# Sum over i in the attention block: one GpSimd addition and four identity matmuls per tile half, and nine experts' weights loaded later

**Trace summary.** One profiled execution on the slowest core, in us unless ns is written; L12 is line 12 of the kernel. 1 busy time (PEld: TensorE's weight loads), 2 busy tenths in 40 slices (PEclk: granted clock), 3 DMA queues, 4 the chain that ended last, 5 costly groups with the idle time before them and its releaser, 6 DMA issues.

```text
span 453.3 us, 6725 instructions
## 1 busy us (share of the span) xinstructions
PE 347.7 (77%) x1792; PEld 264.5 (58%) x1792; DVE 273.7 (60%) x889; ACT 126.1 (28%) x345; POOL 304.9 (67%) x380
## 2 busy tenths in 40 slices
PE   1878687586666379973999999999999999999100
PEld 0767586475565255532786776787666677876100
DVE  5999989989999986992333433343323234433144
ACT  2143012122222326761232333323223323233000
POOL 7599698887387113575577777777777878887510
PEclk9989989889969868996999999999999999999755
DMA  8999910000000000001599999998999987555579
GB/s 281 391 386 362 355 60 12 12 16 13 27 12 14 13 25 14 27 25 49 140 234 238 259 256 251 252 241 226 254 231 251 242 235 168 81 87 72 72 212 341
DMA packets 42324, 72.94 MB, mean 161 GB/s; under 512 B 4912, under 2 KB 31024, under 8 KB 42160
## 3 DMA queue, kind: packets, MB, share of 16 engines
q1 hardware_dynamic: 30000, 55.21, 36.4%
q0 software_dynamic: 12288, 17.31, 21.7%
HBM read 55.19 MB, written 17.31 MB: 160 GB/s over the span
## 4 chain that ended last, share of the span: by engine, by line
PE 40%; DVE 19%; DMA 16%; POOL 12%; issue 11%; ACT 1%; SPq 1%; DVEq 0%; POOLq 0%; ACTq 0%
DMA routed_sum<-prod,slot_token 11%; PE bank L1186 11%; POOL kv L381 5%; PE bank L1079 5%; DVE prod L531 5%; PE bank L1097 4%; PE bank L1205 4%; PE bank L1207 4%; DVE o L543 3%; PE bank L1171 2%; DMA qT<-token_rows,slot_token 2%; POOL prod L397 2%; DVE rank_hot L639 2%; PE bank L1007 2%; POOL routed_sum L478 2%
## 5 line engine op out<-in xcount | busy, mean ns | idle before, releaser
L478 POOL DMA_INDIRECT routed_sum<-prod,slot_token x64 | 101.4, 1585 | 36.8 <-issue 11.2
L1186 PE MATMUL bank<-w_sb,xn 128*128 128x352 f32 x256 | 87.9, 467 | 0.3 <-ACT xn L948 0.3
L465 POOL DMA_INDIRECT qT<-token_rows,slot_token x64 | 67.9, 1060 | 22.9 <-issue 15.8
L381 POOL TENSOR_TENSOR kv<-kT 128x256 f32<-128x256 f32 (+1 forms) x128 | 61.8, 512 | 11.0 <-PE bank L1009 11.0
L1007 PE MATMUL bank<-kv,T 128*128 128x192 f32 x128 | 38.5, 385 | 38.7 <-DVE prod L531 22.4
L1186 PEld LDWEIGHTS bank<-w_sb,xn 128*128 128x128 f32 x256 | 49.4, 194 | 28.8 <-issue 13.2
L781 DVE TENSOR_SCALAR prod<-bank,gate 128x256 f32<-128x256 f32 x64 | 30.9, 483 | 56.5 <-PE bank L1207 32.5
L770 DVE TENSOR_TENSOR he<-ge,bank 128x176 f32<-128x176 f32 x64 | 21.6, 337 | 71.4 <-ACT ge L956 71.4
L956 ACT ACTIVATE ge<-bank 128x176 f32<-128x176 f32 x64 | 20.3, 318 | 132.8 <-PE bank L1186 132.8
L531 DVE TENSOR_TENSOR prod<-bank,qT 128x128 f32<-128x128 f32 (+1 forms) x192 | 51.0, 320 | 3.0 <-POOL o L402 1.8
L1079 PE MATMUL bank<-kT,sw_sb 128*128 128x512 f32 (+1 forms) x96 | 49.7, 621 | 0.9 <-ACT prod L878 0.5
(11 more groups left out here) (117 smaller groups left out, 588.8 us busy)
## 6 DMA issues: line engine op xcount, KB each, us to landing
w_sb<-in_wa SPq DMA_DIRECT2D x64, 480.0 KB, 5.1
routed_sum<-blank SPq DMA_DIRECT2D x2, 2176.0 KB, 19.5
wb_sb<-in_wb SPq DMA_DIRECT2D x64, 48.0 KB, 5.0
token_rows<-rows SPq DMA_DIRECT2D x16, 136.0 KB, 1.7
T<-in_taps SPq DMA_DIRECT2D x4, 512.0 KB, 7.1
T<-routed_sum SPq DMA_DIRECT2D x4, 512.0 KB, 5.4
kT<-routed_sum SPq DMA_DIRECT2D x4, 512.0 KB, 5.6
out<-kT SPq DMA_DIRECT2D x4, 512.0 KB, 4.2
```

Of the source, the lines that this page charges most:

```text
L381: last = pool.tensor_tensor(kv[:, h % KVR, :, part].rearrange("p a (i j) -> p a i j", i=HH2), ki.unsqueeze(3).to_broadcast([P, LB * GB, HH ...
L465: pool.indirect_dma_start(out=xe[:, s, :], out_offset=None, in_=xf_dram, in_offset=bass.IndirectOffsetOnAxis(ap=slot_token[:, e:e + 1], ax ...
L478: pool.indirect_dma_start(out=acc_dram[i], out_offset=bass.IndirectOffsetOnAxis(ap=slot_token[:, e:e + 1], axis=0), in_=ye[:, j % YE_R, :] ...
L1186: last = pe.matmul(HH[j % 2][:, 0:2 * FI], lhsT=xeT[:, j % 2, k, :], rhs=w_sb[:, r, k * 2 * FI:(k + 1) * 2 * FI], start=k == 0, stop=k == 1)
```

**Old kernel.**

- time, median of 3: 452.68 us (452.54 to 453.35)
- the profiled execution: 455.02 us, span 453.3 us
- busy: TensorE, its weight loads: 347.7 us (77%), 264.5 us (58%)
- busy: VectorE, ScalarE, GpSimd: 273.7 us (60%), 126.1 us (28%), 304.9 us (67%)
- chain that ended last: PE, DVE, DMA, POOL, issue: 40%, 19%, 16%, 12%, 11%

**Reference program.**

```python
x = x + attention(ctx, ctx, layernorm(x), kernel, D)
x = x + moe(layernorm(x))

# attention: k, v, q as (B, H, 8, L)
kv = einsum('bhil,bhjl->bijhl', k, v)
y = causal_convolution(kv, kernel) + kv * D
out = einsum('bijhl,bhil->bjhl', y, q)        # product with q, then the sum over i

# moe
scores = softmax(xf @ gate_w.T); gate, idx = top_k(scores, 6)
h = silu(xe @ w1.T) * (xe @ w3.T); ye = h @ w2.T           # xe: up to 128 rows of each expert
out = sum of gate * ye over the 6 + silu(xf @ sw1.T) * (xf @ sw3.T) @ sw2.T
```

**Change tried.** All 64 heads now sum over i in the same way. GpSimd adds the upper half of the i (4 to 7) to the lower half (0 to 3) in one addition and writes the four remaining terms to a new buffer `S`, double by group, whose innermost rows are laid out as (i, head and j). At the end of the group TensorE multiplies each tile's half by the identity, four times for the four i, accumulating in one bank region: this sums over i and transposes at once (32 matmuls a group, where there were eight transposes). VectorE's reductions, GpSimd's second and third addition and the buffer `o` are gone. Sums and additions to X go tile by tile, with two banks in turn. `S` lies in the place of ring slots 7 to 15 of the experts' weights, so only seven experts are loaded at the start and the other nine after the last sum, two behind each row store of a tile. GpSimd's scaling for the second norm moves from head 5 to head 6, and the additions to X of tiles 2 and 3 of a group, with the statistics, from head 3 to head 4.

```diff
...
 FM = 3
 FN = GB * P
 EARLY = 6
+I4 = HD // 2
+FIRST_LOADS = 7
 SPREAD = 56
 
 
...
         xn = sb("xn", [P, GB, L])
         kv = sb("kv", [P, KVR, LB * GB, KV])
         prod = sb("prod", [P, PR, LB * GB, PAIRS])
-        o = sb("o", [P, LB * GB, P])
         st1 = sb("st1", [P, B, 6])
         mv1 = sb("mv1", [P, B, 2])
         ve1 = sb("ve1", [P, B])
...
             kv[:, :, :, :].rearrange("p r a c -> p (r a c)").rearrange("p (m c) -> p m c", c=FN)]
         SILU = T_flat[:, 2 * FM * FN:].rearrange("p (r c) -> p r c", c=FN)
 
+        S = [w_sb[:, :, :].rearrange("p r c -> p (r c)")[:, FIRST_LOADS * WA + i * LB * GB * I4 * P:FIRST_LOADS * WA + (i + 1) * LB * GB * I4 * P
+                                                         ].rearrange("p (a i c) -> p a i c", i=I4, c=P) for i in range(2)]
+
         A0 = kT[:, :, :, :].rearrange("p g a c -> p (g a c)").rearrange("p (t d) -> p t d", d=L)
         A1 = T[:, :, :]
 
...
 
 
             return 0 if isinstance(e, int) and e == E - 1 else j % 2
-
-        def pool_sums(n):
-
-            return n % H in (POOL_SUMS if n >= H else POOL_SUMS_0)
-
-        def sums(n, by_pool):
-
-            return sum(pool_sums(m) == by_pool for m in range(n))
 
         def shift(b, j, d):
 
...
                 sp.dma_start(wb_sb[0:FR, r, :], wb[e, :, :]).then_inc(wb_in[j], 16)
 
             sp.wait_ge(s_wb_zero, 1)
-            for b in range(2):
-                for j in range(BLK):
-                    load_weights(b, j)
-
-
-            with sp.Fori(0, GROUPS) as g:
-                for j in range(GB):
-                    t = GB * g + j
-                    sp.wait_ge(xf_ready, t + 1)
-                    sp.wait_ge(router_step, R_STEPS * t + R_STEPS)
-                    sp.dma_start(xf_dram[bass.ds(t * P, P), :], rows[:, j, :]).then_inc(stored[j], 16)
+            for e in range(FIRST_LOADS):
+                load_weights(*divmod(e, BLK))
+
+
+            e = FIRST_LOADS
+            for t in range(B):
+                j = t % GB
+                sp.wait_ge(xf_ready, t + 1)
+                sp.wait_ge(router_step, R_STEPS * t + R_STEPS)
+                sp.dma_start(xf_dram[t * P:(t + 1) * P, :], rows[:, j, :]).then_inc(stored[j], 16)
+                if t > LEFT:
+                    sp.wait_ge(o_sum, B)
+                    for _ in range(2):
+                        if e < 2 * BLK:
+                            load_weights(*divmod(e, BLK))
+                            e += 1
 
 
             for b in range(2, E // BLK):
...
 
             def sum_i(n):
 
-                if n < 0 or n >= GROUPS * H or not pool_sums(n):
+                if n < 0 or n >= GROUPS * H:
                     return
-                h, k = n % H, sums(n, True)
+                g, h = divmod(n, H)
                 pool.wait_ge(y_used, n + 1)
-                if n >= H:
-                    pool.wait_ge(o_tr, 2 * (n // H))
-                pr = prod[:, n % PR, :, :]
-                half, quarter = PAIRS // 2, PAIRS // 4
-                pool.tensor_tensor(pr[:, :, 0:half], pr[:, :, 0:half], pr[:, :, half:PAIRS], ALU.add).then_inc(pool_half, 1)
-                pool.wait_ge(pool_half, k + 1)
-                pool.tensor_tensor(pr[:, :, 0:quarter], pr[:, :, 0:quarter], pr[:, :, quarter:half], ALU.add
-                                   ).then_inc(pool_quarter, 1)
-                pool.wait_ge(pool_quarter, k + 1)
-                pool.tensor_tensor(o[:, :, h * HD:(h + 1) * HD], pr[:, :, 0:HD], pr[:, :, HD:quarter], ALU.add
-                                   ).then_inc(pool_red_done, 1)
+                if h == 0 and g >= 2:
+                    pool.wait_ge(o_sum, GB * (g - 1))
+                pr = prod[:, n % PR, :, :].rearrange("p a (i j) -> p a i j", j=HD)
+                pool.tensor_tensor(S[g % 2][:, :, :, h * HD:(h + 1) * HD], pr[:, :, 0:I4, :], pr[:, :, I4:HD, :], ALU.add
+                                   ).then_inc(pairs_done, 1)
 
             def early(n):
 
...
 
             def between(g, h):
 
-                if h == 5:
+                if h == 6:
                     scale2(g - 1)
 
             def group(g):
...
                 n = H * g + h
                 dve.wait_ge(conv_done, n + 1)
                 if n >= PR:
-                    by_pool = pool_sums(n - PR)
-                    dve.wait_ge(pool_red_done if by_pool else red_done, sums(n - PR + 1, by_pool))
+                    dve.wait_ge(pairs_done, n - PR + 1)
                 qh = qT[:, g, :, h * HD:(h + 1) * HD]
                 y = Y[n % len(Y)][:, 0:LB * GB * KV].rearrange("p (a c) -> p a c", c=KV)
                 first = y[:, :, 0:ALL].rearrange("p a (i j) -> p a i j", j=HD)
...
                         yij, qh[:, :, i:i + HH2].unsqueeze(3).to_broadcast([P, LB * GB, HH2, n]), ALU.mult)
                 last.then_inc(y_used, 1)
 
-            def sum_i(g, h):
-                n = H * g + h
-                if pool_sums(n):
-                    return
-                dve.wait_ge(y_used, n + 1)
-                if h == 0 and later(g):
-                    dve.wait_ge(o_tr, 2 * g)
-                dve.tensor_reduce(o[:, :, h * HD:(h + 1) * HD],
-                                  prod[:, h % PR, :, :].rearrange("p a (i j) -> p a j i", j=HD),
-                                  AX.X, ALU.add).then_inc(red_done, 1)
-
-            def x2(g):
-                for j in range(GB):
+            def x2(g, tiles):
+                for j in tiles:
                     t = GB * g + j
-                    dve.wait_ge(o_tr, 2 * g + j // 2 + 1)
-                    tr = ATT[g][j // 2]
-                    dve.tensor_tensor(X[:, t, :], X[:, t, :], tr[:, (j % 2) * L:(j % 2 + 1) * L],
-                                      ALU.add).then_inc(x2_done, 1)
+                    dve.wait_ge(o_sum, t + 1)
+                    dve.tensor_tensor(X[:, t, :], X[:, t, :], ATT[g][j % 2][:, 0:L], ALU.add).then_inc(x2_done, 1)
 
             def stats2(g):
 
...
                     at = tile_at(g, h, ticks)
                     if at and place == at_place:
                         step(*at)
-                if h == 3 and place == 0:
-                    x2(g - 1)
-                if h == 3 and place == 2:
+                if h in (3, 4) and place == 0:
+                    x2(g - 1, (0, 1) if h == 3 else (2, 3))
+                if h == 4 and place == 2:
                     stats2(g - 1)
 
             def group(g):
...
                     times_q(g, h)
                     if not first:
                         between(g, h, 1)
-                    if h >= AHEAD:
-                        sum_i(g, h - AHEAD)
-                    elif later(g):
-                        sum_i(g - 1, h - AHEAD + H)
                     if not first:
                         between(g, h, 2)
                     else:
...
                 group(g)
 
 
-            for h in range(AHEAD):
-                sum_i(GROUPS - 1, h - AHEAD + H)
-
             def run(*steps):
                 for step, t in steps:
                     if t < B:
...
 
             run((ranks, LEFT - 1), (rank_onehot, LEFT - 1), (one_over, LEFT), (scores, LEFT), (best, LEFT),
                 (best_experts, LEFT), (experts_out, LEFT), (choose, LEFT))
-            x2(GROUPS - 1)
+            x2(GROUPS - 1, range(GB))
             run((largest, LEFT + 1))
             stats2(GROUPS - 1)
             run((negative, LEFT + 1))
...
                     act.wait_ge(hs_early, n - 1)
                 else:
                     act.wait_ge(s_const, 7)
-                    act.wait_ge(red_done, sums(H * GROUPS, False))
-                    act.wait_ge(pool_red_done, sums(H * GROUPS, True))
+                    act.wait_ge(pairs_done, H * GROUPS)
                 act.activation(th, G[0:rows_of, :], ACT.Tanh, scale=0.5).then_inc(th_ready, 1)
                 act.activation(g, G[0:rows_of, :], ACT.Copy).then_inc(g_emptied, 1)
                 act.wait_ge(th_ready, n + 1)
...
                 pe.matmul(y[:, half:2 * half], lhsT=T[:, h, 0:P], rhs=kv1, start=False, stop=True
                           ).then_inc(conv_done, 1)
 
-            def transpose_o(g):
-
-                pe.wait_ge(red_done, sums(H * g + H, False))
-                pe.wait_ge(pool_red_done, sums(H * g + H, True))
-
-                if g == 0:
-                    pe.wait_ge(q_ready, 2 * GROUPS)
-                elif g == GROUPS - 1:
-                    pe.wait_ge(y_used, H * GROUPS)
-                else:
-                    pe.wait_ge(x2_done, GB * g)
-                for j in range(GB):
-                    for lb in range(LB):
-                        last = pe.transpose(ATT[g][j // 2][:, (j % 2) * L + lb * P:(j % 2) * L + (lb + 1) * P],
-                                            o[:, lb * GB + j, :], ident[:, :])
-                    if j % 2:
-                        last.then_inc(o_tr, 1)
+            def sum_o(g, j):
+
+                t = GB * g + j
+                if j == 0:
```

(25 more changed lines are left out.)

**Predicted.** VectorE was taken to bound attention, then GpSimd and TensorE, both near 30 us a group. Three groups give 15 us, the first about 4, about 5 are given back: net 14, so 439 us, range 428 to 449.

**Outcome.** Change in run time: +2.2%.

The changed kernel takes 462.52 us (median of 4, 462.45 to 466.56), the kernel before 453.01 us beside it: a ratio of 1.0216, 95% interval 1.0142 to 1.0289. It is slower; the forecast was 439 us. The profiled execution took 462.45 us, its span is 460.7 us. A few executions of a kernel take over 1.5% more than its fastest, and the ratios here leave them out.

A forecast was written before the change was run, and what follows sets the result against it.

The forecast's parts named there:

- That the reductions relieve VectorE: Attention: 39 reductions of 1.07 us leave VectorE, 41.6 us in all; its load in each later group drops from 36 to about 26.5.
- The size of TensorE's new work: Identity matmuls at a group's end: 0.22 us for 128 columns, 32 of them 7 us, where eight transposes took 1.04.
- The step from loads of 24, 30 and 30 us to a group of 33: Later attention groups: GpSimd and TensorE both near 30 us, coupled through short rings, give 33 us with waits instead of 38.
- The first group 4 us shorter: First group of 16 heads in attention: its share of the gain, about 4 us.
- Its 30.9 us of GpSimd: GpSimd's load in a group: 16 times two products of 0.51 us and one addition of 0.91.
- Behind the last head 5 us: After attention's last head: 32 matmuls instead of eight transposes, in series with additions to X and routing, give back about 5 us.
- That GpSimd's work counts beside TensorE's: Attention groups: the bound moves to GpSimd and TensorE, both near 30 us.
- The late loads cost nothing: Nine late weight loads between attention and experts: the first seven experts do not need them; no effect expected.
- The strongest way to the other side: GpSimd's addition, writing strided rows, takes 1.4 us instead of 0.91; a group needs 39 us, the kernel 459; slower 0.09.

**Why the prediction was wrong.**

The prediction was 439 us, by 4 to 5 us won in each of the four groups and 5 given back behind the last head. The kernel takes 462.5 for 453.0 us. The main cause is the 32 identity matmuls at the end of each group: with one transpose in the place of each four (and the other three terms left out) the changed kernel takes 444.8 us, 17.7 less, and the experts' first gather starts at 198.7 instead of 218.6 us. A second cost, independent of it, is a VectorE operation that GpSimd held for 6.3 us; with both undone it takes 440.4 us. That this is close to the forecast is chance: the forecast had the matmuls in it, and this kernel doesn't.

Against the forecast's own terms the first gather came 24.5 us late. The three later groups took 39.1, 39.1 and 36.4 us for 33 forecast each, 15.6 too much; the first group won nothing where 4 were forecast; and the three later groups of the kernel before, taken as 38 us each, had really been 31.2, 41.3 and 37.4, 4 us less in all.

- **That the reductions relieve VectorE**: right in direction, wrong in size for the later groups. Its busy time fell by 25.5 us, and in the first group from 97% to 67% (22.55 of 33.9 us). The prediction left VectorE 26.5 us in each later group, read from a stretch of 38 us and not from a whole group. In the third group it had been busy 39.2 us and still was 32.2, more than any of the loads near 30 us that the forecast of 33 was built on.
- **The size of TensorE's new work**: right in the size. From the start of the first to the start of what follows, 16 matmuls of 128 columns take 3.63 us, 0.227 us each, for 0.22 forecast; a group's 32 take 7.3 us for the 7 forecast, where eight transposes had taken 0.87. In the first sums the granted clock of TensorE was lower: after an idle stretch of 2.55 us the first 16 took 5.18 us at a mean granted clock of 0.69, against 3.63 us at 1.00 later.
- **The step from loads of 24, 30 and 30 us to a group of 33**: this step failed. It treated the matmuls as load that overlaps with everything else. They come in two pieces of 3.6 us with one head between, and each engine works in the fixed order of its program. VectorE waited 4.41 us for routing work of TensorE that stood behind the second piece (0.84 us in the kernel before), while a convolved head lay ready for it from 92.8 to 99.8 us. At the first border it waited 4.33, 1.36, 1.61 and 1.37 us for the sums of the four tiles, the first time with a convolved head ready from 46.4 to 54.7 us, and in the 11.1 us from there on GpSimd was busy 4.95 us. The third group took 39.1 us with no engine busy more than 32.2; before it had taken 41.3. With the same matmuls in four pieces of 1.8 us that wait was 2.62 us, the group 36.5 us, and the kernel 452.3 us; without them (one transpose each) 0.81 us and 34.6 us. How much of it another order of VectorE's operations would bring back isn't known.
- **The first group 4 us shorter**: failed. It went from 48.5 to 48.9 us. GpSimd bounds it: two products and one addition are 1.61 us a head in the chain, 25.8 us for 16 heads, and three scalings of the first norm between them 1.25 us each. The prediction gave no working for the 4 us. Its 30.9 us of GpSimd from 14 us on would end at 44.9, near enough to it; that has no term for the scalings, nor for the first heads, where GpSimd waited 3.70 and 0.80 us for a convolution to be done. With the addition half as wide the first group ended 4.6 us earlier.
- **Behind the last head 5 us**: right. From the start of the last sums to the first gather there were 55.1 us for 49.7; the transposes took 4.1 of the 5.3 back.
- **That GpSimd's work counts beside TensorE's**: right, and its part is not small. With the addition half as wide the kernel took 448.1 us, 14 less. The parts of this and of the matmuls overlap and can't be added up.
- **What was not in it at all**: in the second group one multiplication of 64 columns in SBUF on VectorE took 6.56 us for 0.26, ended by GpSimd's first idle moment. The second group lost 7.9 us where 5 had been promised. One wait that gave GpSimd a gap there took the operation to at most 0.82 us and the group's end came 5.1 us earlier; the kernel then took 457.7 us. The Trainium skill, "SBUF — State Buffer", section "Who interferes with whom", says that VectorE's `tensor_scalar` from SBUF to SBUF can use the port pair that it shares with GpSimd, and that then the second to come is blocked for the whole instruction of the other. The trace agrees on who is blocked, but the wait ran over twelve GpSimd instructions, none over 0.72 us. In the kernel with the matmuls in four pieces the same operation was held over one addition alone (0.82 us), with GpSimd's next instruction right behind it.
- **The late loads cost nothing**: right. On the kernel before, the late loads by themselves gave a ratio of 1.0012 (0.998 to 1.0044).
- **The strongest way to the other side** was named as a slower GpSimd addition, with 459 us. The time was near, the reason was not: the addition took 0.76 us on average, less than the 0.91 before, and not 1.4.

By the trace, the transposes gave back 6.2, 4.5 and 5.1 us in the second, third and fourth group and 4.1 behind the last head, 19.9 us at the first gather. What stays open is when GpSimd's instructions hold VectorE over many of them. With the matmuls in pieces the stall was gone with nothing done against it, though GpSimd ran without a gap there too and VectorE's operation began at the same distance from GpSimd's addition, 0.05 us.

**What to carry to other kernels.**

Work that moves from a bound engine to one with idle time is only free if that idle time can be used: reductions spread over 39 heads became bursts of 3.6 us at group borders. So put such work in pieces between the steps of the pipeline, and look at what stands behind each piece in the engine's order: here a small routing result behind the burst held VectorE 4.41 us, with its next product ready. Take the length of a group from two marks of the trace and its loads from that whole group, not from a stretch near it. Before VectorE's relief is booked as gain, look for the next engine in each stretch by itself: in the first group GpSimd was busy for 31.3 of 33.9 us. And where GpSimd comes to run without gaps, look for single VectorE operations many times as long as their others.

**What the runs showed of the hardware.**

- An fp32 transpose through the identity cost TensorE half of what a matmul of the same size costs: eight transposes of 128x128 started within 0.87 us (48.47 to 49.34 in the kernel before), 0.11 us each; 16 accumulating matmuls with the same identity took 3.63 us, 0.227 us each, both at a granted clock of 1.00. The Trainium skill, "TensorE: Matmul & The Clock Gate", section "Terms", calls the transpose mode 4 times as fast for FP32; here it is 2.1 times, with the weight loads in it.
- GpSimd's instructions that stand back to back can hold a VectorE operation over many of them: 6.3 us over twelve instructions in the changed kernel, 5.2 us (5.48 for 0.25) with GpSimd's additions half as wide. They need not: with the matmuls in pieces the operation took 0.82 us beside GpSimd instructions that also stood back to back. One-column operations of VectorE in the same stretch were not held: the negation at 70.33 us took 0.15 us.
